# The short convolution of a state-space block: tapped weights on TensorE, or taps on ScalarE and VectorE behind one product

**Profiler page.** How to read it: one execution, slowest core, us unless ns; L and a number is a source line. 1 busy time by engine, 2 the same in 40 slices (tenths; PEclk the granted TensorE clock), 3 DMA queues, 4 the chain that set the end, 5 groups by cost and what they waited for, 6 DMA issues and landing times.

```text
span 199.5 us, 2699 instructions; the slowest of 8 cores (197.4 to 199.5 us)
## 1 busy us (share of the span) xinstructions
PE 175.5 (88%) x942; PEld 76.6 (38%) x944; DVE 135.5 (68%) x200; ACT 124.0 (62%) x171; POOL 125.7 (63%) x119
## 2 busy tenths in 40 slices
PE   7995999995799997499999676689999999898992
PEld 2442432231133241132333134355555653644571
DVE  0588445259843529974341775999999999698963
ACT  2155165979544688635559794989999980045341
POOL 3558428967995435774261664679869899182354
PEclk9998899999999999999999999999999999999999
DMA  5950000000000000000000007055553643000001
GB/s 109 319 163 0 3 0 0 0 0 3 0 0 0 0 7 2 0 0 3 0 0 0 2 21 145 0 83 76 79 126 70 106 94 53 5 2 2 0 0 53
DMA packets 4989, 7.60 MB, mean 38 GB/s; under 512 B 560, under 2 KB 2160, under 8 KB 4976
## 3 DMA queue, kind: packets, MB, share of 16 engines
q1 hardware_dynamic: 4688, 7.16, 17.1%
q10 hardware_dynamic: 288, 0.27, 0.4%
HBM read 7.14 MB, written 0.29 MB: 37 GB/s over the span
## 4 chain that ended last, share of the span: by engine, by line
PE 46%; ACT 22%; DVE 10%; issue 10%; POOL 8%; DMA 3%; POOLq 0%; DVEq 0%; ACTq 0%
PE row_banks L524 10%; PE kd_banks L422 9%; ACT u_scaled L854 8%; PE kd_banks L538 7%; ACT weight L797 7%; ACT weight L837 6%; PE row_banks L490 5%; POOL weight L1277 4%; DVE lag L1092 3%; PE kd_banks L445 3%; DMA w_in<-in_w_in 3%; POOL dt L1293 2%; PE kd_banks L490 2%; PE kd_banks L510 2%; POOL u L1244 1%
## 5 line engine op out<-in xcount | busy, mean ns | idle before, releaser
L797 ACT ACTIVATE weight<-row_banks 128x2048 f32<-128x2048 f32 x24 | 45.0, 1876 | 34.6 <-PE row_banks L524 34.5
L1277 POOL TENSOR_TENSOR weight<-weight,u_side 128x512 f32<-128x512 f32 (+1 forms) x24 | 43.7, 1820 | 36.0 <-ACT weight L797 33.7
L1055 DVE TENSOR_TENSOR weight<-weight,kd_banks 128x1536 f32<-128x1536 f32 (+1 forms) x24 | 35.5, 1485 | 30.4 <-ACT weight L797 30.3
L1293 POOL TENSOR_TENSOR dt<-lag,xc 128x512 f32<-128x512 f32 x31 | 38.7, 1275 | 9.0 <-DVE lag L1092 6.2
L524 PE MATMUL row_banks<-a_diag,lag 32*128 32x512 f32 x192 | 27.4, 639 | 6.0 <-ACT weight L797 5.9
L611 PE MATMUL kd_banks<-dt,packed 128*128 128x512 f32 x64 | 30.0, 596 | 0.1
L538 PE MATMUL kd_banks<-weight,b_sides 128*32 128x512 f32 x192 | 25.4, 604 | 1.7 <-POOL weight L1277 1.7
L837 ACT ACTIVATE weight<-dt,a_neg 128x512 f32<-128x512 f32 x32 | 21.1, 710 | 0.0
L854 ACT ACTIVATE u_scaled<-u_tokens,b_tokens 128x256 f32<-128x256 f32 x46 | 19.7, 497 | 0.7 <-PE row_banks L568 0.5
L1092 DVE TENSOR_TENSOR_SCAN lag<-weight,h,kd_banks 128x512 f32<-128x512 f32 x16 | 20.0, 1259 | 0.0
L1092 DVE TENSOR_TENSOR_SCAN lag<-weight,h,row_banks 128x512 f32<-128x512 f32 x16 | 19.4, 1254 | 0.0
(11 more groups left out here) (148 smaller groups left out, 250.1 us busy)
## 6 DMA issues: line engine op xcount, KB each, us to landing
xc<-c_stage SPq DMA_DIRECT2D x16, 256.0 KB, 4.6
gate<-in_w_ffn SPq DMA_DIRECT2D x1, 560.0 KB, 7.3
taps_bc<-in_taps SPq DMA_DIRECT2D x2, 256.0 KB, 5.9
pre_t<-in_x_pre SPq DMA_DIRECT2D x1, 512.0 KB, 8.8
pre_t<-in_x_pre SPq DMA_DIRECT2D x1, 257.5 KB, 4.9
seg_t<-in_x_seg SPq DMA_DIRECT2D x1, 257.5 KB, 8.0
x_res<-in_x_rows SPq DMA_DIRECT2D x1, 256.0 KB, 8.6
out<-out_rows SPq DMA_DIRECT2D x4, 64.0 KB, 1.5
```

The lines of the kernel that those rows point to most:

```text
L797: fn(two.rearrange("p n t -> p (n t)"), row_banks[:, :, :].rearrange("p b t -> p (b t)"), ACT.Exp).then_inc(w_ready, 1)
L1055: V.tensor_tensor(w, w, by, ALU.mult).then_inc(v_weighted, 1)
L1277: G.tensor_tensor(w, w, by, ALU.mult).then_inc(p_weighted, 1)
L1293: G.tensor_tensor(prod_at(s, half), h_at(s, half), c_row_at(s), ALU.mult).then_inc(prod_ready, 1)
```

**Old kernel.**

| what | value |
|---|---|
| median of 3 runs | 201.14 us (200.45 to 201.65) |
| profiled execution, its own time | 201.64 us |
| its span on the slowest core | 199.5 us (cores 197.4 to 199.5) |
| busy: TensorE, VectorE, ScalarE, GpSimd | 175.5, 135.5, 124.0, 125.7 us |
| L422, the products with tapped weights, 32 | 15.7 us, 612 ns each |
| L797, the exponentials, 24 | 45.0 us, 1876 ns each |
| one tap on ScalarE, 128x512 (L757), in the first chunk | 0.69 us |
| L1055, VectorE's part of the units, 24 | 35.5 us, 1485 ns each |
| chain that ended last | PE 46%, ACT 22%, DVE 10%, issue 10%, POOL 8%, DMA 3% |

**Reference program.**

```python
def _forward(x, W_in, conv_w, conv_b, W_x, A_log, D_param, dt_bias, W_out):
    x_branch, z = jnp.split(x @ W_in, 2, axis=-1)             # 256 channels each
    xc = causal_depthwise_conv(x_branch, conv_w)              # 4 taps per channel
    xc = silu(xc + conv_b)
    ssm = xc @ W_x                                            # B and C (16 states each), one logit
    dt = softplus(ssm[..., -1:] + dt_bias); A = -exp(A_log)
    h = h * exp(dt * A) + (dt * xc) * B                       # scan over tokens, per channel and state
    y = (sum_states(h * C) + xc * D_param) * silu(z)
    return y @ W_out

x = layernorm(x + _forward(x, ...))
x = layernorm(x + fp4_ffn(x, w_gate, w_up, w_down))           # x is (2, 2048, 128)
```

**Change tried.** The eight products with tapped weights that each later chunk took (four taps, two halves) go. For every chunk TensorE multiplies W_in with the 515 tokens of the chunk and its halo, one half at a time, into two adjoining PSUM banks. ScalarE applies tap 0 out of PSUM and VectorE taps 1 to 3, into xc, and SiLU reads xc. The products stand in the units 0 and 2 of the chunk ahead (1 and 3 for the core's own tokens), where the old ones were spread over four units. The load of the broadcast taps and GpSimd's eight multiplications that made the tapped weights are dropped.

```diff
-AT_CONV = ((0, 0, 1, 1, 2, 2, 3, 3), (0, 0, 1, 1, 2, 2, 3, 3), (1, 1, 2, 2, 3, 3, 4, 4))
+AT_PROJECT = ((0, 2), (0, 2), (1, 3))
...
-        fir_bank = [wide(kd_banks, 0), wide(kd_banks, 2)]
+        def fir_bank(c, half):
+            return wide(kd_banks, 2 * half if c == 0 else 0)
+
+        def moved(c, half, tap):
+            first = tap if c == SEG else HALO - tap
+            return fir_bank(c, half)[:, first:first + T]
...
-                sp.dma_start(taps_bc[:, at, :], taps[:, at, :].broadcast_to([P, P, NTAP])).then_inc(taps_loaded[half], 16)
...
-            def conv(c, half, taps):
-
-                if (half, taps[0]) == (0, 0):
-                    if c == 1:
-                        pe.wait_ge(pre_loaded, 16)
-                        pe.wait_ge(wc_ready, NH)
-                        pe.wait_ge(fir[0], NTAP)
-                    if c == SEG:
-                        pe.wait_ge(x_loaded, 32)
+            def project(c, half):
+
+                if c == 1 and half == 0:
+                    pe.wait_ge(pre_loaded, 16)
+                if c == SEG and half == 0:
+                    pe.wait_ge(z_kept, NH)
+                elif c > 0 and half == 0:
                     pe.wait_ge(dt_ready, NH * c)
-                    pe.wait_ge(lag_ready, NH * min(c, N_PRE))
-                    pe.wait_ge(b_sides_ready, min(c, N_PRE))
-                if c == SEG and taps[0] == 0:
-                    pe.wait_ge(z_kept, half + 1)
-                for tap in taps:
-                    if c == SEG:
-                        moving = seg_t[:, tap:tap + T]
-                    else:
-                        first = OFF[c] + HALO - tap
-                        moving = pre_t[:, first:first + T]
-                    last = mm(k_bank[half], w_conv[:, tap, half * P:(half + 1) * P], moving,
-                              start=tap == 0, stop=tap == NTAP - 1)
-                if taps[-1] + 1 == NTAP:
-                    last.then_inc(conv_done[half], 1)
-
-            def project(half):
-
-                bank = fir_bank[half]
-                mm(bank[:, 0:T], w_in[:, half * P:(half + 1) * P], pre_t[:, 0:T], start=True, stop=True)
-                mm(bank[:, T:T + HALO], w_in[:, half * P:(half + 1) * P], pre_t[:, T:T + HALO],
-                   start=True, stop=True).then_inc(projected, 1)
+                    pe.wait_ge(lag_ready, NH * c)
+                    pe.wait_ge(b_sides_ready, c)
+                if c > 0 and half == 1:
+                    pe.wait_ge(fir[0], NTAP * (c + 1))
+                bank = fir_bank(c, half)
+                x, first = (seg_t, 0) if c == SEG else (pre_t, OFF[c])
+                by = w_in[:, half * P:(half + 1) * P]
+                mm(bank[:, 0:T], by, x[:, first:first + T], start=True, stop=True)
+                mm(bank[:, T:T + HALO], by, x[:, first + T:first + T + HALO], start=True, stop=True).then_inc(projected, 1)
...
-                    for step in range(NH * NTAP):
-                        if AT_CONV[c][step] == j: conv(c + 1, step // NTAP, range(step % NTAP, step % NTAP + 1))
+                    if j == AT_PROJECT[c][0]: project(c + 1, 0)
+                    if j == AT_PROJECT[c][1]: project(c + 1, 1)
...
-            def first_tap(half):
+            def first_tap(c, half):
                 act.wait_ge(loaded, 16)
-                act.wait_ge(projected, half + 1)
-                fn(xc[:, half, tokens(0)], fir_bank[half][:, HALO:HALO + T], ACT.Identity,
+                act.wait_ge(projected, NH * c + half + 1)
+                fn(xc[:, half, tokens(c)], moved(c, half, 0), ACT.Identity,
                    scale=fir_taps[:, half, 0:1]).then_inc(fir[half], 1)
 
-            def silu_first(half):
-                act.wait_ge(fir[half], NTAP)
-                x = xc[:, half, tokens(0)]
+            def silu_x(c, half):
+                act.wait_ge(fir[half], NTAP * (c + 1))
+                x = xc[:, half, tokens(c)]
                 fn(x, x, ACT.Silu, bias=conv_bias[:, half:half + 1]).then_inc(xc_ready, 1)
-
-            def silu_x(c, half):
-                act.wait_ge(conv_done[half], c)
-                fn(xc[:, half, tokens(c)], k_bank[half], ACT.Silu, bias=conv_bias[:, half:half + 1]).then_inc(xc_ready, 1)
...
+                if j == AT_PROJECT[c][0]: first_tap(c + 1, 0)
+                if j == AT_PROJECT[c][1]: first_tap(c + 1, 1)
...
+            def later_taps(c, half):
+
+                x = xc[:, half, tokens(c)]
+                for tap in range(1, NTAP):
+                    vec.wait_ge(fir[half], NTAP * c + tap)
+                    V.scalar_tensor_tensor(x, moved(c, half, tap), fir_taps[:, half, tap:tap + 1], x,
+                                           ALU.mult, ALU.add).then_inc(fir[half], 1)
...
+                if j == AT_PROJECT[c][0]: later_taps(c + 1, 0)
+                if j == AT_PROJECT[c][1]: later_taps(c + 1, 1)
...
-            for half in reversed(range(NH)):
-                pool.wait_ge(w_loaded, 16)
-                pool.wait_ge(taps_loaded[half], 16)
-                at = slice(half * P, (half + 1) * P)
-                for tap in range(NTAP):
-                    last = G.tensor_tensor(w_conv[:, tap, at], w_in[:, at], taps_bc[:, at, tap], ALU.mult)
-                last.then_inc(wc_ready, 1)
```

More of the change, by code:

```diff
@@ L126, in turn_drives, with mamba_ffn_program @@
     return sum(t < s for t in TURN_DRIVES)
-def mamba_ffn_program(nc, x_pre, x_seg, x_rows, pack, taps, w_in_d, w_out_d, w_ffn, c_stage, out):
+def mamba_ffn_program(nc, x_pre, x_seg, x_rows, pack, w_in_d, w_out_d, w_ffn, c_stage, out):
     ctx = ExitStack()
@@ L151, in mamba_ffn_program @@
         w_in = sb("w_in", [P, 2 * DI])
-        taps_bc = sb("taps_bc", [P, DI, NTAP])
-        w_conv = sb("w_conv", [P, NTAP, DI])
         a_neg = sb("a_neg", [P, NH, NS])
@@ L279, in mamba_ffn_program @@
         w_loaded = sem("w_loaded")
-        taps_loaded = [sem(f"taps_loaded{half}") for half in range(NH)]
         pre_loaded = sem("pre_loaded")
@@ L288, in mamba_ffn_program @@
         fills = sem("fills")
-        wc_ready = sem("wc_ready")
         skip_ready = sem("skip_ready")
@@ L299, in mamba_ffn_program @@
         fir = [sem(f"fir{half}") for half in range(NH)]
-        conv_done = [sem(f"conv_done{half}") for half in range(NH)]
         xc_ready = sem("xc_ready")
@@ L666, in _ @@
             for half in range(NH):
-                project(half)
+                project(0, half)
             stay_warm(b_bank[0], WARM_FIR)
@@ L803, in keep_weights @@
                 nc.scalar.copy(to, k_bank[n % 2][:, 0:FP]).then_inc(w_kept, 1)
-            first_tap(1)
-            silu_first(0)
-            silu_first(1)
+            first_tap(0, 1)
+            silu_x(0, 0)
+            silu_x(0, 1)
             exp_tables()
@@ L1164, in _ @@
                 vec.wait_ge(projected, half + 1)
-                x = xc[:, half, tokens(0)]
-                for tap in range(NTAP):
[L1167 to L1173, removed]
+                if half == 0:
+                    V.tensor_scalar(xc[:, 0, tokens(0)], moved(0, 0, 0), fir_taps[:, 0, 0:1], None,
+                                    ALU.mult).then_inc(fir[0], 1)
+                later_taps(0, half)
             vec.wait_ge(fills, 3)
@@ L1380 @@
     common = {
-        "taps": np.ascontiguousarray(arrays["attn_conv_w"].reshape(1, DI, NTAP)),
         "w_in": np.ascontiguousarray(arrays["attn_W_in"]),
@@ L1406 @@
     nc = bacc.Bacc("TRN2", target_bir_lowering=False, num_devices=1)
-    order = ("x_pre", "x_seg", "x_rows", "pack", "taps", "w_in", "w_out", "w_ffn")
+    order = ("x_pre", "x_seg", "x_rows", "pack", "w_in", "w_out", "w_ffn")
     args = [nc.dram_tensor("in_" + n, in_maps[0][n].shape, F32, kind="ExternalInput").ap() for n in order]
```

**After the run.** The kernel now needs 1.1% less time.

The kernel after takes 199.44 us (median of 10 executions, 197.36 to 200.41), the kernel before 201.5 us (10, 200.45 to 201.85). The ratio is 0.9887, 95% interval 0.9855 to 0.9919: faster by 1.1%, 2.1 us, where 5.4 us were forecast.

What follows compares the result with a forecast made beforehand. TensorE bounds units with convolution products (3.98 us), ScalarE's exponential sets a 3.23 us floor. Gains of 4.5 us (second and third chunks) and 0.9 us (first) sum to 5.4 us, off 201.1: 195.7 us, range 193.2 to 199.0.

Steps and rivals of the forecast that it cites:

- The pace of the units: Units ahead of the SiLU: 3.98 us with convolution products falls to about ScalarE's floor of 3.23 us, gaining about 0.75 us each.
- forecast gains of 0.9, 2.25 and 2.25 us for the three chunks: First chunk one unit and a bit, 0.9 us; second chunk units 0 to 2, third units 1 to 3, 0.75 us each.
- SiLU out of SBUF: SiLU reading from SBUF was to give back some 0.3 us, outside the 5.4 us sum.
- The rival: In-order queues couple, VectorE's taps delay its multiplications: six groups, 13.7 us, onto the path, 209.4 us; slower given 0.05.
- The start: At the kernel's start, less load traffic may bring as much as SiLU from SBUF gives back, some 0.3 us.

**Why the forecast missed.**

The forecast was 195.7 us, from a gain of 5.4 us; measured were 199.44 us, a gain of 2.1 us.

**The pace of the units: right, with one size off.** A chunk of 512 tokens is worked off in eight units of exponents, exponential, multiplication and sum. The forecast said that a unit with convolution products takes 3.98 us because TensorE is full, that ScalarE's exponential sets a floor of 3.23 us, and that the product with W_in fits under it. Measured are 3.24 and 3.14 us for such units. The forecast gains of 0.9, 2.25 and 2.25 us for the three chunks came out as 1.6, 2.4 and 2.2 us in seven of eight cores. The first was sized too small: two units of the first chunk gained (0.9 and 0.75 us), where one "and a bit" had been counted. SiLU out of SBUF gives back 1.33 - 1.26 = 0.07 us for each pair, 0.2 us in all, near the 0.3 us supposed.

**The rival: wrong in its price.** It said that VectorE's taps would delay its multiplications and put up to 13.7 us onto the path. The taps took 2.32 us for each half and did delay the multiplication behind them, by some 0.6 us, but the next exponents still waited 1.00 us for ScalarE, not for VectorE, and the units kept their 3.14 and 3.24 us.

**The start: the first step that failed.** The forecast said that less load traffic at the start may bring 0.3 us. Instead the start lost 2.8 us: the first large exponential (the first of the 24 units) moved from 23.1 to 25.9 us in the median core. The dropped loads of the broadcast taps had stood in front of the 560 KB of feed-forward weights. Without them these start 0.93 us earlier, next to the parameters that the first tap waits for, and the parameters landed 8.1 instead of 6.25 us after their issue in the median core, and the first tap of the convolution started 1.7 us later. With the useless load put back the kernel took 197.49 us, and the parameters landed in 6.45 us; with the later loads held until the parameters had landed it took 196.92 us, and they landed in 3.75 us. The Trainium skill, page "DMA: Bandwidth & Descriptors", section "Issuing engines are not separate DMA queues", says that loads issued by different engines run on the same 16 DMA engines and interleave; these runs agree (3.75, 6.25 and 8.1 us in the median core for one load on ScalarE's queue, by what SyncE issued). The other 1.1 us of the 2.8 goes with a low clock at 15 to 26 us, which 7 of 8 cores had after and 3 of 8 before: from the first tap to the first large exponential, cores without it took 15.1 to 15.4 us and cores with it 16.5 us or more. That it follows from the longer wait is not shown; in the six variants, also in one whose parameters landed nearly as late (7.55 us), 2 to 4 of 8 cores had it.

**The clock: the step that the forecast left out.** It took TensorE's products at the duration they had and the units alike on all cores. The tapped products of unit 1 (the second of the 24, numbered from 0) had filled a time in which TensorE has nothing else, as the sums begin only two units later. Without them it stands still for 1.99 us, and in some cores it was granted 1.2 GHz instead of 2.4 behind that pause. In the slowest core of the profiled execution the exponents then took 2.09 instead of 1.14 us, and its first chunk 31.65 instead of 28.8 us, 2.9 us lost; in the variants that left the pause open such cores lost 1.4 or 2.9 us. As the slowest of eight cores is the metric, one such core is enough; the slowest core was 2.6 us above the median core instead of 0.75 to 1.15. A mean clock of 0.975 or less over the span is a mark of the cores that met it, and finds 8 of the 9 that the profiles of the four kernels with the pause show. It stands in 17 of 64 core spans of the kernel after, in 31 of 96 of the three other kernels that left the pause open, in 0 of 96 of the three in which six products of zeros filled it, and in 0 of 112 of the kernel before. With unit 1 so filled (and the taps' load back) the kernel took 195.25 us, with three products of zeros in each of 14 other units instead 197.52 us. The Trainium skill, page "TensorE: Matmul & The Clock Gate", section "What's actually happening", says that TensorE's clock follows how busy it has been lately; these counts agree.

**The main cause, outright.** The units gained all that was forecast and more (6.2 us in seven of eight cores, against 5.4). The start gave back 1.6 to 2.5 us, because a dropped load had kept a larger one off the parameters (1.6 and 1.95 us with that load put back, 2.5 us with the later loads held), and the low clock behind a new pause of TensorE gave back 2.3 us, as the slowest core counts. With the dropped load put back and TensorE's pauses filled, the kernel takes 195.16 us, ratio 0.970 (0.9638 to 0.9761); the forecast was 195.7 / 201.14 = 0.973.

**What to carry to other kernels.**

When a change drops a load, look at what moves up in its queue and which load the first instruction waits for; issue that one alone, or hold the others until it has landed. When a change takes work off TensorE, ask at each place whether it leaves a pause where it was busy, above all where a pipeline fills, and put products without waits there. On several cores, forecast the slowest one: compare its distance to the median core before and after, since a gain in the median can hide there.

**What the runs showed of the hardware that was not expected.**

- A pause of 1.99 us was followed by 1.2 GHz for some 3 to 7 us in a quarter to a third of the cores (17 of 64 and 31 of 96 core spans), and not in their neighbours, which ran the same program with the same pause. Six products of zeros, 1.47 us, kept it away: none of 24 profiled cores shows it, and none of 96 core spans has the mean clock that marks it. In 8 of the 9 cores whose profile shows it, a pause of 0.52 us stood shortly before, and an earlier low clock had ended some 6 us ahead of this one.
- The pauses that the kernel after has in later units, most of them of 0.6 to 1.3 us, brought no low clock between 38 and 110 us in any of the eight profiles.
- One load of 137.5 KB took 3.2 to 4.5 us from issue to landing with nothing issued on SyncE's queue until it had landed, but the first 257.5 KB ahead of it, 5.5 to 7.5 us with 512 KB of taps and then 560 KB of weights there, and 7.0 to 8.9 us with the 560 KB first.
- Around 114 to 123 us, where the units end, 6 of 8 cores of the kernel after and 3 to 8 of 8 in its variants show 1.2 GHz for about 3 us, against 2 of 8 before (at 121 to 126 us). In the kernel after it costs some 0.5 us (82.9 us from the last exponential to the end, 82.4 without it), and it was not studied.
